# A four-layer graph network: the last tile's keys of the first graph step made from its weights, direct keys and early sources

**Profiler page.** The page is one execution under the profiler, slowest core; times in us unless marked ns, Lnnn a source line. Parts: engine busy times, 40 slices in busy tenths (PEclk is TensorE's granted clock), DMA queues, the critical chain, the costliest instruction groups (busy, mean ns, idle before and its releaser), DMA issues. The chain is left out here.

```text
span 2710.2 us, 23118 instructions
## 1 busy us (share of the span) xinstructions
PE 2489.5 (92%) x7880; PEld 1094.1 (40%) x7880; DVE 2148.1 (79%) x2437; ACT 1554.1 (57%) x2497; POOL 451.6 (17%) x276
## 2 busy tenths in 40 slices
PE   5899899888997999999989889999999995999999
PEld 3344344344453433444434444444444442222224
DVE  5899999999965999999999976355555554899883
ACT  6899999999417999998699411122222224021202
POOL 0332122245301321223346100000000000000000
PEclk9899899999998999999999999999999997999999
DMA  7323111110001342223220030332222222001202
GB/s 245 126 86 107 53 38 34 38 40 28 29 18 54 105 136 75 72 72 99 78 87 24 24 132 31 105 102 96 94 93 94 93 78 79 30 19 48 87 9 86
DMA packets 142156, 199.54 MB, mean 74 GB/s; under 512 B 14672, under 2 KB 89296, under 8 KB 136528
## 3 DMA queue, kind: packets, MB, share of 16 engines
q1 hardware_dynamic: 142032, 197.99, 22.5%
HBM read 151.61 MB, written 46.33 MB: 73 GB/s over the span
## 5 line engine op out<-in xcount | busy, mean ns | idle before, releaser
L643 DVE SCALAR_TENSOR_TENSOR g_junk<-g_prob,g_next_trial 128x2048 uint8<-128x2048 f32 x462 | 1096.4, 2373 | 15.5
L772 ACT ACTIVATE g_junk_act<-g_prob,g_neg_trial 128x2048 uint8<-128x2048 f32 x175 | 350.2, 2001 | 3.2
L768 ACT ACTIVATE g_junk_act<-g_prob,g_neg_trial 128x2048 uint8<-128x2048 f32 x175 | 350.0, 2000 | 2.3
L584 POOL TENSOR_SCALAR g_met_trial<-g_next_trial 128x4 f32<-128x4 f32 (+1 forms) x126 | 183.3, 1455 | 1005.2 <-DVE g_next_trial L649 696.0
L2017 DVE SCALAR_TENSOR_TENSOR e_prob<-e_source,reach,edge 128x2048 f32<-128x2048 f32 (+1 forms) x160 | 298.5, 1919 | 40.7 <-PE e_acc L2048 14.4
L987 PE MATMUL g_psum<-g_B,g_late_room 128*128 128x512 f32 x512 | 241.2, 619 | 32.4 <-ACT g_late_room L698 23.0
L2048 PE MATMUL e_acc<-e_prob,Wh 128*64 128x512 f32 x1024 | 231.0, 601 | 21.3 <-ACT Wh L1937 20.2
L987 PE MATMUL g_psum<-room,g_late_room 128*128 128x512 f32 x512 | 235.5, 607 | 9.7 <-ACT g_late_room L698 7.4
L585 POOL TENSOR_SCALAR g_next_trial<-g_next_trial 128x4 f32<-128x4 f32 (+1 forms) x126 | 235.0, 1865 | 9.0
L1404 PE MATMUL t_psO<-V,t_PT 128*128 128x512 f32 x512 | 230.0, 597 | 0.5 <-ACT t_PT L1313 0.5
L1385 PE MATMUL t_psL<-hT,Wh 128*128 128x512 f32 x512 | 222.5, 592 | 3.9 <-DVE room L1267 2.4
(11 more groups left out here) (215 smaller groups left out, 3102.5 us busy)
## 6 DMA issues: line engine op xcount, KB each, us to landing
g_adj_T<-in_adj_t_dram SPq DMA_DIRECT2D x256, 128.0 KB, 2.4
room<-in_adj_dram SPq DMA_DIRECT2D x16, 1024.0 KB, 8.1
room<-in_adj_t_dram SPq DMA_DIRECT2D x16, 1024.0 KB, 6.0
g_late_room<-in_adj_dram SPq DMA_DIRECT2D x12, 1024.0 KB, 5.2
y<-g_late_room SPq DMA_DIRECT2D x32, 256.0 KB, 3.2
g_row_in<-y SPq DMA_DIRECT2D x32, 256.0 KB, 2.9
x<-t_x_rows SPq DMA_DIRECT2D x32, 256.0 KB, 2.6
e_source<-src SPq DMA_DIRECT2D x8, 1024.0 KB, 6.6
```

Source lines behind the costliest of these rows:

```text
L584: nc.gpsimd.tensor_scalar(met_trial[:, k % 2, 0:w], next_trial[:, k % 2, 0:w], hi, None, ALU.mult).then_inc(choices_set, 1)
L643: chain(nc.vector.scalar_tensor_tensor(out=junk[:, :], in0=row, scalar=at[:, m:m + 1], in1=row, op0=ALU.is_ge, op1=ALU.mult, accum_out=mas ...
L768: chain(nc.scalar.activation(junk_act[:, :], row, ACT.Sign, bias=neg_trial[:, :], accum_out=balance[:, :]))
L772: chain(nc.scalar.activation(junk_act[:, :], row, ACT.Relu, bias=neg_trial[:, :], accum_out=excess[:, :]))
```

**Old kernel.**

| | before |
|---|---|
| median of 3 runs | 2709.21 us (2708.86 to 2711.81) |
| the profiled execution | 2711.97 us, its span 2710.2 us |
| PE busy | 2489.5 us (92%) |
| DVE busy | 2148.1 us (79%) |
| ACT busy | 1554.1 us (57%) |
| POOL busy | 451.6 us (17%) |
| granted clock, mean | 0.971 |

**Reference program.**

```python
def _adj_from_feats(Xa, W1, W2, W3):
    logits = (Xa @ W1) @ W2 @ (Xa @ W3).T
    order = argsort(-logits, axis=1)
    probs = softmax(take_along_axis(logits, order), axis=1)
    keep = arange(n)[None, :] < (sum(cumsum(probs) < 0.9, axis=1) + 1)[:, None]
    return softmax(logits where kept, else -inf, axis=1)
R = (S + eye) / rowsum
Xf, Xa = X, X
for s in range(2):
    A = _adj_from_feats(Xa, W1, W2, W3)
    Xf = R @ Xf
    Xa = A @ Xa
    Z = Z + (Xf @ U1s[s] + Xa @ U2s[s])
...
# last layer, per head h
Wh = x @ W[h]; e_src = Wh @ a1[h]; e_dst = Wh @ a2[h]
att = softmax(where(adj > 0, leaky_relu(e_src[:, None] + e_dst[None, :]), -9e15))
h = elu(att @ Wh)
```

**Change tried.** In step 0 tile 15 no longer waits for its 512-wide product. VectorE scales its masked row by the inverse of its sum, one more operation on a 128x2048 row. The stacked keys and queries of step 0 are loaded (`xwin`) and turned (`xw`) ahead of time into `key_rows`; tile 15's transposed row is multiplied with them (`km`, 16 products with 128 columns), which gives its keys and queries at once. Its 512-wide product, turned copy, `uy` and `ue` come behind the first six scores of step 1, and so do `uy` and `ue` of tiles 14, 12 and 13. For the last five tiles of step 0 (14, 11, 12, 13, 15) ScalarE copies the keys from PSUM into both halves of `g_KK`; only their queries go to DRAM. The query tiles 2 and 3 of step 0 have buffers of their own. The order tables of all engines are changed, in step 1 too.
In the attention phase the source rows of all but the last four tiles are loaded back; one-hot columns of the identity spread the source rows of heads 0 and 1 over the partitions on TensorE, and ScalarE raises them into SBUF that the last layer reads as its first pair. The square roots of the last turns stand at other places in ScalarE's order. The last layer's first `load_source` and `raise_source` are gone. (A branch for adj with entries of one isn't taken here.)

```diff
-mm:0.12.3 tr:0.13.0 tr:0.13.1 ue:0.14 turn:0.12 mm:0.13.0 kq:0.12 tr:0.13.2 mm:0.13.1 tr:0.13.3 mm:0.13.2 mm:0.13.3 tr:0.15.0
-tr:0.15.1 uy:0.11 turn:0.13 mm:0.15.0 kq:0.13 tr:0.15.2 mm:0.15.1 tr:0.15.3 mm:0.15.2 mm:0.15.3 turn:0.15 ue:0.11 kq:0.15
-uy:0.12 ue:0.12 scores:1.0 scores:1.1 scores:1.2 scores:1.3 scores:1.4 scores:1.5 uy:0.13 ue:0.13 uy:0.15 ue:0.15 rel:0.10
...
+mm:0.13.3 turn:0.13 ue:0.11 kq:0.13 tr:0.15.0 tr:0.15.1 km:0.15.0 km:0.15.1 tr:0.15.2 tr:0.15.3 km:0.15.2 km:0.15.3 scores:1.0
+scores:1.1 scores:1.2 scores:1.3 scores:1.4 scores:1.5 uy:0.14 ue:0.14 uy:0.12 ue:0.12 uy:0.13 ue:0.13 mm:0.15.0 mm:0.15.1
+mm:0.15.2 mm:0.15.3 turn:0.15 uy:0.15 ue:0.15 rel:0.10 rel:0.11 rel:0.12 rel:0.13 rel:0.14 scores:1.6 rel:0.15 scores:1.7
+rel:1.0 scores:1.8 tr:1.0.0 tr:1.0.1 rel:1.1 mm:1.0.0 tr:1.0.2 rel:1.2 scores:1.9 mm:1.0.1 tr:1.0.3 mm:1.0.2 mm:1.0.3 rel:1.3
...
-kkin:1.7 yout:0.7 eout:0.7 kqout:0.8 kkin:1.8 yout:0.8 kqout:0.9 kkin:1.9 eout:0.8 kqout:0.10 kkin:1.10 yout:0.9 eout:0.9
-yout:0.10 eout:0.10 kqout:0.14 kkin:1.14 yout:0.14 kqout:0.11 kkin:1.11 eout:0.14 kqout:0.12 kkin:1.12 yout:0.11 kqout:0.13
-kkin:1.13 kqout:0.15 kkin:1.15 eout:0.11 yout:0.12 q:1.2 eout:0.12 q:1.3 q:1.4 q:1.5 q:1.6 q:1.7 yout:0.13 eout:0.13 cin:1.0
...
+kkin:1.1 kkin:1.2 kkin:1.3 kkin:1.4 kkin:1.5 kkin:1.6 kkin:1.7 kkin:1.8 yout:0.8 kqout:0.9 kkin:1.9 eout:0.8 kqout:0.10
+kkin:1.10 yout:0.9 eout:0.9 yout:0.10 eout:0.10 kqout:0.14 kqout:0.11 yout:0.11 kqout:0.12 kqout:0.13 eout:0.11 kqout:0.15
+q:1.2 q:1.3 q:1.4 q:1.5 q:1.6 q:1.7 yout:0.14 eout:0.14 yout:0.12 eout:0.12 yout:0.13 eout:0.13 cin:1.0 cin:1.1 cin:1.2 cin:1.3
...
                         sp.wait_ge(q0_out[n // T % 2], 16 * (n // T // 2 + 1))
-                    if n >= 2:
-                        sp.wait_ge(scores_done, 2 * (n - 1))
+                    if n >= 4:
+                        sp.wait_ge(scores_done, 2 * (n - 3 if n < 6 else n - 1))
                     if s:
-                        sp.wait_ge(kq_out[place[0, i] % 2], 32 * (place[0, i] // 2 + 1))
+                        sp.wait_ge(kq_out[place[0, i] % 2], kq_stored(place[0, i]))
                     for half in range(2):
-                        sp.dma_start(q_tile[half * A:(half + 1) * A, n % 2, :], q_dram[s][:, i * P:(i + 1) * P]).then_inc(q_in[n % 2], 16)
+                        sp.dma_start(q_of(n)[half * A:(half + 1) * A, :], q_dram[s][:, i * P:(i + 1) * P])\
+                            .then_inc((q_next if 2 <= n < 4 else q_in)[n % 2], 16)
                 elif what == "b0out":
...
                     n = place[0, i]
-                    sp.wait_ge(s_emptied, s_turn["kq", 0, i] + 1)
-                    sp.dma_start(k_dram[:, i * P:(i + 1) * P], kq_row[0:A, n % 2, :]).then_inc(kq_out[n % 2], 16)
+                    sp.wait_ge(s_emptied, s_turn["km" if (0, i) == final else "kq", 0, i] + 1)
+                    if n < FETCHED:
+                        sp.dma_start(k_dram[:, i * P:(i + 1) * P], kq_row[0:A, n % 2, :]).then_inc(kq_out[n % 2], 16)
                     sp.dma_start(q_dram[1][:, i * P:(i + 1) * P], kq_row[A:2 * A, n % 2, :]).then_inc(kq_out[n % 2], 16)
+                elif what == "xwin":
+                    sp.wait_ge(t_filled, max(t_turn["tr", 0, tile, CH - 1] for tile in (8, 9)) + 1)
+                    sp.dma_start(heads_T[0:A, :], KK[0:A, :]).then_inc(stack_in, 16)
+                    sp.dma_start(heads_T[A:2 * A, :], q_dram[0]).then_inc(stack_in, 16)
                 elif what == "kkin":
                     n = place[0, i]
+                    sp.wait_ge(stack_in, 32)
                     sp.wait_ge(scores_done, 2 * NT)
-                    sp.wait_ge(kq_out[n % 2], 32 * (n // 2 + 1))
+                    sp.wait_ge(kq_out[n % 2], kq_stored(n))
                     for half in range(2):
...
                     nc.vector.reciprocal(inv_kept[:, n:n + 1], kept[:, n:n + 1]).then_inc(inv_done, 1)
+                    if (s, i) == final:
+                        dve.wait_ge(inv_done, masked[s, i] + 1)
+                        nc.vector.tensor_scalar(row, row, inv_kept[:, n:n + 1], None, ALU.mult).then_inc(row_scaled, 1)
                 elif what == "inv":
...
                 elif what == "pt":
+                    if (s, i) == final:
+                        from_T(t_turn["tr", s, i, rest[0]], rows_T[:, rest[0] * 512:(rest[0] + 1) * 512])
+                        continue
                     m = CH * place[s, i] + rest[0]
...
                     from_T(t_turn["tr", s, i, rest[0]], PT[:, m % 2, :])
+                elif what == "xwe":
+                    from_T(t_turn["xw", s, i], key_rows[:, 4 * i:4 * (i + 1), :].rearrange("p n a -> p (n a)"))
                 elif what == "xa":
                     act.wait_ge(inv_done, masked[s, i] + 1)
-                    scale = inv_kept[:, n:n + 1]
+                    scale = None if (s, i) == final else inv_kept[:, n:n + 1]
                     if s:
...
                     m = place[s, i]
-                    if m >= 2:
-                        act.wait_ge(kq_out[m % 2], 32 * (m // 2))
-                    empty("kq", (s, i), kq_row[:, m % 2, :])
+                    if m < 2:
+                        act.wait_ge(scores_done, 2 * 4)
+                    else:
+                        act.wait_ge(kq_out[m % 2], kq_stored(m - 2))
+                    if m < FETCHED:
+                        empty("kq", (s, i), kq_row[:, m % 2, :])
+                        continue
+                    bank = psS[s_turn["km" if (s, i) == final else "kq", s, i] % 2]
+                    if (s, i) == final:
+                        act.wait_ge(key_filled, 1)
+                    else:
+                        act.wait_ge(s_filled, f_turn["kq", s, i] + 1)
+                    act.wait_ge(scores_done, 2 * NT)
+                    act.wait_ge(stack_in, 32)
+                    for half in range(2):
+                        nc.scalar.copy(KK[half * A:(half + 1) * A, i * P:(i + 1) * P], bank[0:A, 0:P]).then_inc(kk_copied, 1)
+                    nc.scalar.copy(kq_row[A:2 * A, m % 2, :], bank[A:2 * A, 0:P]).then_inc(q_staged, 1)
+                    act.wait_ge(kk_copied, 2 * (G + m - FETCHED + 1))
+                    act.wait_ge(q_staged, G + m - FETCHED + 1)
+                    act.sem_inc(s_emptied, 1)
                 elif what == "uye":
...
                         else:
-                            pe.wait_ge(kk_in, 32 * NT)
+                            pe.wait_ge(kk_in, 32 * FETCHED)
+                            pe.wait_ge(kk_copied, 2 * (G + NT - FETCHED))
                             pe.wait_ge(exp_done, NT)
...
                         pe.wait_ge(exp_done, n - 1 if i < RAMP else n)
-                    pe.wait_ge(q_in[n % 2], 32 * (n // 2 + 1))
+                    if 2 <= n < 4:
+                        pe.wait_ge(q_next[n % 2], 32)
+                    else:
+                        pe.wait_ge(q_in[n % 2], 32 * (n // 2 + (n < 2)))
                     for c in range(CH):
                         half = slice((c % 2) * A, (c % 2 + 1) * A)
-                        mm = nc.tensor.matmul(L(i)[:, c * 512:(c + 1) * 512], q_tile[half, n % 2, :], KK[half, c * 512:(c + 1) * 512],
+                        mm = nc.tensor.matmul(L(i)[:, c * 512:(c + 1) * 512], q_of(n)[half, :], KK[half, c * 512:(c + 1) * 512],
                                               start=True, stop=True)
...
                     c = rest[0]
-                    if c == 0:
+                    if c == 0 and (s, i) == final:
+                        pe.wait_ge(row_scaled, 1)
+                    elif c == 0:
                         pe.wait_ge(mask_done, masked[s, i] + 1)
...
                         j = 4 * c + jj
-                        mm = nc.tensor.matmul(bank, PT[:, m % 2, jj * P:(jj + 1) * P], rows[:, j, :], start=(j == 0), stop=(j == NT - 1))
+                        turned = rows_T[:, j * P:(j + 1) * P] if (s, i) == final else PT[:, m % 2, jj * P:(jj + 1) * P]
+                        mm = nc.tensor.matmul(bank, turned, rows[:, j, :], start=(j == 0), stop=(j == NT - 1))
                     mm.then_inc(pt_used if c < CH - 1 else a_filled, 1)
+                elif what == "xw":
+                    if i == 0:
+                        pe.wait_ge(stack_in, 32)
+                    to_T(t_turn[what, s, i], [heads_T[:, (4 * i + m) * P:(4 * i + m + 1) * P] for m in range(4)])
+                    t_used += 1
+                elif what == "km":
+                    c = rest[0]
+                    pe.wait_ge(t_emptied, t_turn["tr", s, i, c] + 1)
+                    if c == 0:
+                        bank_S(s_turn[what, s, i])
+                        s_used += 1
+                    bank = psS[s_turn[what, s, i] % 2]
+                    for jj in range(4):
+                        j = 4 * c + jj
+                        mm = nc.tensor.matmul(bank[:, 0:P], key_rows[:, j, :], rows_T[:, j * P:(j + 1) * P], start=(j == 0), stop=(j == NT - 1))
+                    if c == CH - 1:
```

(86 more changed lines are left out.)

244 lines of the change are left out of this document (119 added, 125 removed).

**After the run.** The edit saved 0.8% of the run time.

| | before | after |
|---|---|---|
| median | 2709.35 us (2708.86 to 2711.81, 4 runs) | 2688.66 us (2683.22 to 2695.53, 4 runs) |
| ratio, 95% interval | | 0.992 [0.9903, 0.9938] |
| span of the profiled execution | 2710.2 us | 2681.4 us |
| the same two kernels timed again, on another chip | 2711.44 us (11 runs) | 2691.55 us (2689.13 to 2692.39, 6 runs) |
| ratio, 95% interval | | 0.9921 [0.9908, 0.9934] |

The change is faster by 20.7 us, 19.9 us when timed again. Its executions differ more than those of the kernel before, and the first profile is of the fastest of them; where single microseconds count, a second profile of the changed kernel (span 2689.7 us) is read beside it.

A forecast was written before the change was run, and what follows sets the result against it. VectorE was taken to set step 1's pace, with TensorE nearly full. Gains of 15 us at the graph turn, 6.5 us from the raised pair and 3 us from the square roots summed to 24.5 us off: 2685 us, between 2670 and 2699 us.

The forecast's parts named there:

- the turn of the graph steps: Between graph steps 0 and 1: VectorE's first maximum comes sooner; about 15 us stay, with the early query tiles.
- the raised first pair of source rows: Start of the last layer: the pair raised in the attention phase spares load and raising; VectorE starts 6.5 us sooner.
- the moved square roots: In ScalarE's order before the last layer: moving them gives back most of TensorE's 4.15 us wait, say 3 us.
- VectorE's gap at the turn shrinks by 23 us: Between tile 15's mask and step 1: first maximum some 14 us after the mask instead of 37, about 23 us gained.
- a third of it is lost: In step 1: TensorE has only 5 us in 100 for some 20 deferred us, so a third of VectorE's gain goes.
- the forecast's own mechanism: In step 1: TensorE, busy 95.02 of 100 us, must take in some 20 deferred us, losing a third of the gain.
- The early query tiles: At the turn from step 0 to step 1: counted within the 15 us that stay, with no size of their own.
- The forecast's other side: In step 1: nearly full TensorE makes the step longer, taking both gains, for 2716 us; slower was given 0.04.

**Why the prediction was nearly right in the sum, and wrong in its parts.**

Forecast were 2685 us, 24.5 us less than before; measured were 2688.66 us, and 2691.55 us when timed again, about 20 us less. The time lies in the range of 2670 to 2699 us. The three terms of the sum were 15 us for the turn of the graph steps, 6.5 us for the raised first pair of source rows, and 3 us for the moved square roots. Measured apart they are 9.0 us, nothing, and 12.4 us. The sum held because the errors had different signs, and that is luck.

**The main causes of the outcome.** First, VectorE's idle time at the turn of the steps fell from 37.1 to 12.1 us; with the graph phase changed alone the kernel took 2702.41 us against 2711.44 us, 9.0 us less. Second, two square roots on ScalarE moved behind copies that TensorE waited for, at the end of the attention phase; with them added and nothing else, the kernel took 2689.97 us, another 12.4 us less. The traces show the same two sizes: the last two rows of the attention phase lie 17.6 instead of 24.9 us apart (7.4 us by the unrounded times), and the last of them lies 19.0 instead of 24.0 us ahead of the exponential of reach.

**That VectorE's gap at the turn shrinks by 23 us: right.** It shrank by 25.0 us. Each part of the change there bears on it. With tile 15's own product put back ahead of the scores, the gap was 25.0 us and the time 11.1 us higher. With the last keys sent through DRAM again, it was 19.8 us and the time 10.1 us higher. With six deferred products put back ahead of the scores, it was 34.5 us and the time 16.0 us higher, which makes the new order the largest of the three. These prices are no shares of the 9.0 us that the graph phase's change is worth, as each is as large or larger: none of the three kernels was faster than one with the old graph phase and only the rest of the change (2697.28 us), and the last took 10.3 us longer. Through DRAM the keys took 2.6 us for the store and 2.7 us for the load. The Trainium skill, DMA: Bandwidth & Descriptors, on the anatomy of one DMA, gives each DMA a fixed cost of about 2 us beside the time for its bytes, most of it the receipt of the write, for DMAs that GpSimd issues; these were issued by SyncE, and the trace agrees. Two such DMAs in a row stood on the path between two graph steps in the kernel before.

**That a third of it is lost: too low.** Kept were 9.0 of 25 us, not 15 of 23. The forecast named TensorE as the engine that takes it back, for its deferred work. TensorE has 20 to 25 us more in the stretch from the first maximum to its last product of the phase, which got 11 to 18 us longer. But with most of six deferred products left out right behind the first scores of step 1, an estimate of 16 us by their usual times, the kernel took 2695.82 us and was no faster, so the length of these products isn't the price by itself. With ScalarE's old order among the first six exponentials VectorE got 6 us back and the kernel took 2694.94 us, so that isn't it either. The traces show three places of loss. ScalarE's bisection of its third tile in step 1 ends 9.2 us later after the first maximum (457.5 against 448.3 us), and only 3.5 us later when the six products and ScalarE's copies of them stand ahead of the scores. From the mask of tile 9 on TensorE has 20 us more to do (240.8 us busy of 254.6, against 220.7 of 246.3 us), 14 us of it products with the transposed adjacency, of which its new order for step 1 has one block more there. And it comes to tile 15's transposes 9.2 us after the mask instead of 1.7 us. So two causes fit and neither is shown: ScalarE's copies out of the deferred products, since no kernel was run without them, and a TensorE that is nearly full to the end of step 1, which is the forecast's own mechanism, since no kernel was run with the deferred work and the old order of step 1. Why 16 us are lost and not 8 stays open.

**What the forecast of this turn passed over.** By the forecast TensorE would still finish tile 13 behind the scaling of tile 15's row. In the changed kernel it is done with tile 13 long before and idles for 9.24 us just ahead of tile 15's transposes, while the two products of tile 14 with the U matrices, 3.6 us each and with their input long turned, wait behind the scores. No kernel was run with them in that gap. The early query tiles, which the forecast counted in with its 15 us, weren't measured apart either.

**That the raised pair saves 6.5 us: wrong, it saves nothing measurable.** With the pair undone the kernel took 2689.97 us against 2691.55 us, the intervals overlap, and from the exponential of reach to VectorE's first weight lie 12.9 us without it and 11.7 us with it (11.1 to 14.5 us in the eight profiles that have it). The forecast counted ScalarE's two raises, 4.4 us, and by its sum left some 1.5 us for all else. It left out two waits. ScalarE waits 2.1 to 4.7 us for TensorE to spread the last source rows: a pair of these records took 1.12 us at a granted clock of 1.00, but the clock fell in this stretch, though the records of the first profile show TensorE busy in it with these eight-row products, and at 0.50 (1.2 GHz) a pair took 1.91 us. And VectorE starts 3.2 to 4.1 us after ScalarE in the new phase, waiting for nothing that the profile shows. Before, VectorE waited 12.92 us, up to ScalarE's first raise, so such a start would not have shown.

**That the square roots give 3 us: far too low.** Only the wait of 4.15 us in the last turns was seen. A turn earlier there was another: ScalarE stood in two square roots that wait for VectorE's statistics (0.20 and 3.13 us), with a table load of 1.28 us ahead of them, while transposed rows lay ready in PSUM. TensorE waited 4.80 us, and its next eight products ran in 5.72 us instead of 3.70 us, at a granted clock of 0.60. By the Trainium skill, ScalarE: Activation LUTs, on what ACT_TABLE_LOAD costs, one takes about 1283 ns, with which the trace agrees; it puts a drain of about 1380 ns beside it, which isn't seen here, as the load starts 0.02 us after the copy ahead of it has ended and the square root 0.2 us after the load. These copies are what TensorE waited for, and ScalarE's wait of 3.13 us was paid by them, as they stood behind it in its order.

**That it could turn slower: it didn't.** The forecast's other side, 2716 us through a step 1 that takes all of both gains, was not reached; step 1 took back 11 to 18 of the 25 us, and the rest of the change kept its gain beside it: 13.4 us with the old graph phase, 10.9 us with the new one.

**What to carry to other kernels.**

Where one engine idles between two steps, the tiles' way to it is worth shortening, but what is moved behind it comes back in part: here 9 of 25 us stayed, and neither shortening the moved products nor restoring ScalarE's order behind the turn won back the rest. Look first whether a part of it fits in a gap that another engine has ahead of the turn. Before pricing a seam, read the order of the engine that empties PSUM in its last turns: square roots that wait for another engine, ahead of ready copies, cost 12.4 us here, more than the whole new data path of the graph phase brought. A wait that is taken away can show what it was hiding: here VectorE's start in a new phase, 3.2 to 4.1 us after ScalarE's, and products at a clock that had fallen.

**What the runs showed of the hardware that was not expected.**

- The cost of TensorE's waits doesn't end with the wait. After idling 6.75 us it took 5.83 us for eight records that take 3.60 us otherwise, after 4.80 us 5.72 us instead of 3.70 us, and after 5.68 us the scores took 5.99 us instead of 3.70 us; the granted clocks were 0.58, 0.60 and 0.61. In the changed kernel the eight transposes after an idle time of 9.24 us took 1.97 us, the next eight 1.04 us.
- The clock also fell while TensorE's records show no idle time: in the first profile of the change it was 1.00 until 2243 us and 0.50 from 2245.7 us on, with TensorE busy for 9.4 of the 9.4 us from 2240.0 us on, all but 0.6 us of it on products with 8 rows.
- The first VectorE instruction of the last layer began 3.2 to 4.1 us after ScalarE's first, with nothing named in the profile, in all eight profiles where no load stood ahead of it.
